# Mixer: the tanh of a tile kept in the PSUM bank of its projection

## What was changed

The SBUF tile `th` goes. The tanh of a tile is written into the PSUM bank that its projection was in, the final multiplication reads it there, and a projection waits for the final multiplication (`final`) of the tile two before it. On ScalarE the tanh of a convolution tile stands at the head of its unit; for a gate tile the value is copied first, and the tanh then overwrites the bank in place. On VectorE the final multiplication stands ahead of the taps of the next tile. The lists of semaphores, with `gate_copied` added, are left out.

```diff
@@ -127,7 +127,6 @@
         xbc = b.sb("xbc", [P, 2, CONV, WIDTH])
         d_over_dt = b.sb("d_over_dt", [P, 2, H])
         gate = b.sb("gate", [P, 2, 4, GROUP])
-        th = b.sb("th", [P, 2, GROUP])
         decay = b.sb("decay", [P, 2, 2, 512])
         cb = b.sb("cb", [P, 2, G, Q])
         sums = b.sb("sums", [P, 2, 4, H])
...
@@ -379,10 +378,7 @@
                     if g == 0 and j % 4 == 0:
                         pe.wait_ge(w_lo_ready, j // 4 + 1)
 
-                    if tile >= 2 and (tile - 2) % 16 < CONV:
-                        pe.wait_ge(conv_read, CONV * ((tile - 2) // 16) + (tile - 2) % 16 + 1)
-                    if tile >= 2 and (tile - 2) % 16 >= CONV:
-                        pe.wait_ge(gate_read, 4 * ((tile - 2) // 16) + (tile - 2) % 16 - CONV + 1)
+                    wait(pe, final, tile - 1)
                     to_proj = ps_proj[:, tile % 2]
                     cols = slice(j * P, (j + 1) * P)
                     for k in range(KD):
@@ -484,7 +480,7 @@
             pe.wait_ge(x_lo_ready, 1)
             run(pe, body)
 
-            pe.wait_ge(gate_read, 4 * TILES)
+            pe.wait_ge(final, 16 * TILES)
             pe.wait_ge(mags_ready, 4)
             nc.tensor.matmul(ps_proj[:, 0, 0:3], ones[:], mags[:], start=True, stop=True).then_inc(mags_done, 1)
 
@@ -531,6 +527,15 @@
                 q, s = m // 4, m % 4
                 n = 16 * i + m
                 c = 4 * i + q
+                if 0 <= n + LEAD - 2 < UNITS and (n + LEAD - 2) % 16 < CONV:
+                    tile = n + LEAD - 2
+                    g, j = tile // 16, tile % 16
+                    if g == 0:
+                        act.wait_ge(conv_read, j + 1)
+                    else:
+                        act.wait_ge(spilt, CONV * (g - 1) + j + 1)
+                    wait(act, final, tile - 1)
+                    nc.scalar.activation(ps_proj[:, tile % 2], xbc[:, g % 2, j, 0:GROUP], ACT.Tanh).then_inc(th_ready, 1)
                 if inside(i, 4, q, CHUNKS):
                     act.wait_ge(stage_done, n + 1)
                     wait(act, diag_done, n - 1)
@@ -568,15 +573,6 @@
                         nc.scalar.activation(cb[:, sl].rearrange("z (k a) s -> z k a s", a=2)[:, :, odd],
                                              ps_misc[:, 0:4 * Q].rearrange("z (k s) -> z k s", k=4),
                                              ACT.Copy).then_inc(cb_ready, 1)
-                if 0 <= n + LEAD - 2 < UNITS and (n + LEAD - 2) % 16 < CONV:
-                    tile = n + LEAD - 2
-                    g, j = tile // 16, tile % 16
-                    if g == 0:
-                        act.wait_ge(conv_read, j + 1)
-                    else:
-                        act.wait_ge(spilt, CONV * (g - 1) + j + 1)
-                    wait(act, final, tile - 1)
-                    nc.scalar.activation(th[:, tile % 2], xbc[:, g % 2, j, 0:GROUP], ACT.Tanh).then_inc(th_ready, 1)
                 if 0 <= n + LEAD < UNITS:
                     tile = n + LEAD
                     g, j = tile // 16, tile % 16
@@ -596,9 +592,10 @@
                         z = j - CONV
                         wait(act, final, tile - 1)
                         wait(act, gated, 4 * (g - 1))
-                        nc.scalar.activation(th[:, tile % 2], projected, ACT.Tanh, bias=z_b[:, z:z + 1], scale=0.5)
                         nc.scalar.activation(gate[:, g % 2, z], projected, ACT.Identity,
-                                             bias=z_b[:, z:z + 1], scale=0.5).then_inc(gate_read, 1)
+                                             bias=z_b[:, z:z + 1], scale=0.5).then_inc(gate_copied, 1)
+                        act.wait_ge(gate_copied, 4 * g + z + 1)
+                        nc.scalar.activation(projected, projected, ACT.Tanh, bias=z_b[:, z:z + 1], scale=0.5).then_inc(gate_read, 1)
                 if inside(i, 4, q + 1, CHUNKS):
                     sl = (q + 1) % 2
                     if s == 1:
@@ -751,6 +748,16 @@
                     assemble(q % 2, 0)
                 if inside(i, 4, q + 1, CHUNKS) and s >= 2:
                     update_state((q + 1) % 2, s - 2, c + 1)
+                if 0 <= n + LEAD - 2 < UNITS:
+                    tile = n + LEAD - 2
+                    g, j = tile // 16, tile % 16
+                    if j < CONV:
+                        v.wait_ge(th_ready, CONV * g + j + 1)
+                        to = xbc[:, g % 2, j, 0:GROUP]
+                    else:
+                        v.wait_ge(gate_read, 4 * g + j - CONV + 1)
+                        to = gate[:, g % 2, j - CONV]
+                    nc.vector.scalar_tensor_tensor(to, ps_proj[:, tile % 2], 1.0, to, ALU.add, ALU.mult).then_inc(final, 1)
                 if 0 <= n + LEAD - 1 < UNITS and (n + LEAD - 1) % 16 < CONV:
                     tile = n + LEAD - 1
                     g, j = tile // 16, tile % 16
@@ -782,16 +789,6 @@
                         wait(v, st_done, 2 * (c + 1))
                         nc.vector.tensor_tensor(x_dec[:], turned, sums[:, sl, 1, :, None].broadcast_to([P, H, HP]),
                                                 ALU.mult).then_inc(xdec_ready, 1)
-                if 0 <= n + LEAD - 2 < UNITS:
-                    tile = n + LEAD - 2
-                    g, j = tile // 16, tile % 16
-                    if j < CONV:
-                        v.wait_ge(th_ready, CONV * g + j + 1)
-                        to = xbc[:, g % 2, j, 0:GROUP]
-                    else:
-                        v.wait_ge(gate_read, 4 * g + j - CONV + 1)
-                        to = gate[:, g % 2, j - CONV]
-                    nc.vector.scalar_tensor_tensor(to, th[:, tile % 2], 1.0, to, ALU.add, ALU.mult).then_inc(final, 1)
                 if inside(i, 4, q - 1, CHUNKS):
                     if s == 0:
                         slot, t0 = in_group(c - 1)
```

More of the change, by code:

```diff
@@ L152, in mixer_phase @@
         ps_misc = b.ps("ps_misc", [P, 512])
-        (init, x_hi_ready, x_lo_ready, proj_done, begun, conv_read, gate_read, spilt, taps, th_ready, final, spill_clear,
+        (init, x_hi_ready, x_lo_ready, proj_done, begun, conv_read, gate_copied, gate_read, spilt, taps, th_ready, final, spill_clear,
          decay_done, exp_done, g_ready, diag_done, assembled, sums_done, sums_ready, xt_done, blocks_ready, xdec_ready,
@@ L156, in mixer_phase @@
          y_ready, yt_done, gated, yg_hi_ready, yg_lo_ready, out_done, bn_done, stat_done, stage_done, stage_read, out_read, inverse_ready, d_ready, mags_ready, mags_done, limits_ready) = (b.sem(n) for n in (
-            "init x_hi_ready x_lo_ready proj_done begun conv_read gate_read spilt taps th_ready final spill_clear "
+            "init x_hi_ready x_lo_ready proj_done begun conv_read gate_copied gate_read spilt taps th_ready final spill_clear "
             "decay_done exp_done g_ready diag_done assembled sums_done sums_ready xt_done blocks_ready xdec_ready "
```

## What the kernel has to compute

```python
xBCzA = jnp.einsum('bld,ed->ble', input_, in_proj_w)
xBC = xBCzA[..., :CONV_DIM]
z = xBCzA[..., CONV_DIM:CONV_DIM + D_INNER]
y = jax.lax.conv_general_dilated(xt, conv1d_weight, (1,), [(KSIZE - 1, 0)], feature_group_count=CONV_DIM, ...)
xBC = jax.nn.silu(jnp.transpose(y + conv1d_bias[None, :, None], (0, 2, 1)))
...
y_ssm = ssd_chunk_scan(x_in * dt[..., None], -dt, Bm, Cm, CHUNK)
yf = (y_ssm + Du).reshape(b, L, D_INNER)
out = jnp.einsum('bld,ed->ble', yf * jax.nn.silu(z + z_bias), out_proj_w)
```

## Baseline

| | |
|---|---|
| median of 3 runs | 805.64 us (804.89 to 827.05) |
| span of the profiled execution, slowest core (core 6) | 800.9 us |
| busy over the span | PE 636.8 us (80%), DVE 580.1 (72%), ACT 364.6 (46%), POOL 341.9 (43%) |
| 120 to 180 us | of 60 us: PE 50.9, DVE 51.0, ACT 33.1, POOL 35.0; granted clock 0.94 |
| 240 to 300 us | of 60 us: PE 54.6, DVE 49.8, ACT 36.3, POOL 37.5; granted clock 0.94 |
| tanh of a convolution tile on ScalarE (x48) | 616 to 637 ns |
| final multiplication of a convolution tile (x48) | 677 to 4036 ns, median 684 |
| one tap on VectorE (x144) | 733 to 755 ns |

### Its profile

How to read it: one execution, slowest core, us unless ns; L and a number is a source line. 1 busy time by engine, 2 the same in 40 slices (tenths; PEclk the granted TensorE clock), 3 DMA queues, 4 the chain that set the end, 5 groups by cost and what they waited for, 6 DMA issues and landing times. The chain is left out here.

```text
span 800.9 us, 14355 instructions; the slowest of 8 cores (787.8 to 800.9 us)
## 1 busy us (share of the span) xinstructions
PE 636.8 (80%) x5258; PEld 501.8 (63%) x5258; DVE 580.1 (72%) x1203; ACT 364.6 (46%) x649; POOL 341.9 (43%) x303
## 2 busy tenths in 40 slices
PE   5756987899688998889877459986897867398992
PEld 5534655667566776666655348876797654377882
DVE  2865799968999689987676387874895576635555
ACT  3744664566355665545553034441685501241220
POOL 4742555565645664545778030000444225212231
PEclk9977999989799898989999569997998878678998
DMA  8101000000000000004000230002441000000000
GB/s 252 56 15 31 6 10 13 13 11 12 4 14 12 11 14 5 12 12 128 16 14 16 67 108 1 1 1 55 135 126 62 1 2 1 5 1 0 1 1 27
DMA packets 32197, 25.48 MB, mean 32 GB/s; under 512 B 16264, under 2 KB 29252, under 8 KB 32128
## 3 DMA queue, kind: packets, MB, share of 16 engines
q1 hardware_dynamic: 30512, 22.97, 10.1%
q10 hardware_dynamic: 1616, 1.61, 0.7%
HBM read 23.24 MB, written 1.31 MB: 31 GB/s over the span
## 5 line engine op out<-in xcount | busy, mean ns | idle before, releaser
L702 POOL TENSOR_TENSOR mix_decay<-mix_decay,mix_cb 128x512 f32<-128x512 f32 x128 | 167.8, 1334 | 40.6 <-ACT mix_cb L568 24.1
L770 DVE SCALAR_TENSOR_TENSOR mix_xbc<-mix_ps_proj,keep_small,mix_xbc 128x512 f32<-128x512 f32 x144 | 108.0, 750 | 15.7 <-ACT mix_xbc L593 11.4
L561 ACT ACTIVATE mix_decay<-mix_ps_decay 128x1024 f32<-128x1024 f32 x64 | 65.7, 1026 | 46.4 <-PE mix_ps_decay L353 44.4
L306 PE MATMUL mix_ps_misc<-mix_decay,mix_x_blocks 128*32 128x128 f32 x1024 | 44.3, 294 | 38.3 <-DVE all_u L830 30.4
L73 PE MATMUL mix_ps_proj<-keep_x_hi,keep_w_hi 128*128 128x512 f32 x128 | 64.2, 502 | 13.0 <-DVE mix_xbc L770 9.8
L306 PEld LDWEIGHTS mix_ps_misc<-mix_decay,mix_x_blocks 128*32 128x32 f32 x1024 | 26.2, 114 | 50.6 <-issue 41.7
L74 PE MATMUL mix_ps_proj<-keep_x_lo,keep_w_hi 128*128 128x512 f32 x128 | 54.6, 427 | 0.0
L794 DVE SCALAR_TENSOR_TENSOR mix_xbc<-mix_th,mix_xbc 128x512 f32<-128x512 f32 x48 | 47.9, 998 | 8.8 <-ACT mix_th L579 8.8
L75 PE MATMUL mix_ps_proj<-keep_x_hi,keep_w_lo 128*128 128x512 f32 x128 | 54.0, 422 | 0.0
L593 ACT ACTIVATE mix_xbc<-mix_ps_proj,keep_small 128x512 f32<-128x512 f32 x48 | 37.2, 776 | 30.8 <-PE mix_ps_proj L75 30.8
L853 DVE TENSOR_TENSOR mix_state<-mix_state,mix_sums 64x256 f32<-64x256 f32 x64 | 38.3, 599 | 17.8 <-PE mix_ps_off L448 16.5
(11 more groups left out here) (403 smaller groups left out, 1911.0 us busy)
## 6 DMA issues: line engine op xcount, KB each, us to landing
sum_gu_raw<-w_gate_up SPq DMA_DIRECT2D x8, 512.0 KB, 4.5
keep_mov<-parts_scratch SPq DMA_DIRECT2D x192, 4.0 KB
all_u<-x_groups SPq DMA_DIRECT2D x4, 512.0 KB, 9.5
mix_xbc<-w_proj SPq DMA_DIRECT2D x4, 512.0 KB, 10.3
mix_x_res<-x SPq DMA_DIRECT2D x16, 128.0 KB, 2.0
sum_d_raw<-w_down SPq DMA_DIRECT2D x8, 256.0 KB, 4.9
keep_stat<-parts_scratch SPq DMA_DIRECT2D x96, 8.0 KB
mix_xbc<-w1T SPq DMA_DIRECT2D x1, 768.0 KB, 6.6
```

The costliest lines, as they stand in the source:

```text
L306: mm = nc.tensor.matmul(stage[32 * k:32 * k + 32, t * P:(t + 1) * P], x_blocks[:, q % 2, h:h + 2].rearrange("z h b p -> z (h b p)"), decay ...
L561: nc.scalar.activation(decay[:, m % 2], ps_decay[:], ACT.Exp).then_inc(exp_done, 1)
L702: mm = nc.gpsimd.tensor_tensor(d4[:, t], d4[:, t], cb[:, sc % 2, g:g + 1, :].broadcast_to([P, 8, Q]), ALU.mult)
L770: mm = nc.vector.scalar_tensor_tensor(to, ps_proj[:, tile % 2], conv_w[:, j, 3 - d:4 - d], to, ALU.mult, ALU.add)
```

## On the chip

New time over old: 1.0612, so slower.

The changed kernel takes 854.03 us (median of 5 runs) against 805.64 us before: ratio 1.0612, 95% interval 1.0585 to 1.0640. It is 6% slower. The profiled execution's span is 849.8 us on its slowest core, core 3.

The account below looks back on a forecast made before the run. The prediction had TensorE and VectorE taking turns, both busy for most of 105 to 382 us. Its terms -5 + 23 + 4 = +22, less 3 for the clock, gave +19: 824 us, range 802 to 842.

Parts of the forecast that it names:

- +4 us: First 12 tiles, without scan work: tanh 0.63 and multiplication 0.75 enter the two-bank loop, 0.7 us a tile less hidden loads.
- +23: Tiles beside the scan: projections wait for the final multiplication behind the state update; 2 us a chunk stay, over 11.5 chunks.
- The second of the two waits worked out there: Next unit's projection, started at 180.80, could start only at 182.9, after state addition ending 182.05 and multiplication: 2.1 us later.
- -5 us: VectorE's final multiplication, reading tanh from PSUM, nears 750 ns from 998: 12 us plus some 3, about a third on the path.
- -3 us: Whole kernel: the clock may rise with the added idle time, taking 3 us off the +22.
- The way named in which it would not be slower: VectorE paces every unit, projections have slack and VectorE's 15 us come off instead: 791 us.

## Review

### Why the prediction was wrong

The forecast was 824 us (802 to 842), +19; measured was 854, +48. The direction was right, the size too small by more than half.

**The main cause.** A PSUM bank is now held until the final multiplication, and that multiplication stands late in the in-order programs: on VectorE behind the assembly of the output and the state update, and in the first stretch its tanh stands on ScalarE behind the next tile's first tap. TensorE's idle time ahead of projections rose from 13.0 to 69.5 us on core 6. The kernels with one thing altered were timed beside a kernel before of 802.9 us, where the changed kernel's ratio of 1.0612 gives 852.1. With the hold taken away, the new order kept and the tanh in SBUF the kernel took 818.2 us; with the hold kept and the tanh in SBUF 889.0. With the hold and the tanh in PSUM kept and only the order altered in those two places it took 799.4 us, ratio 0.9951 to before. So neither the hold by itself nor the tanh in PSUM makes the loss, but the hold together with the place of the work that ends it. No run has this last order without the hold, so what the held bank still costs there is open.

**The step that failed first: "+4 us" for the first 12 tiles.** The prediction took tanh and multiplication as an addition of 1.4 us to a loop that two banks share, 0.7 us a tile less what loads hide. Measured on core 6 were 15.1 us. The loop isn't shared in that way: the tanh of a tile stood in ScalarE's program behind the first tap of the next tile, which waits for that tile's projection, which waits for the multiplication before. One tile went round in 5.1 to 7.4 us in seven of the first eight intervals. With the tanh moved ahead of that first tap for tiles 0 to 10, and nothing else, the first gate tile came at 70.4 us instead of 84.6 and the kernel took 841.6 us; seven of the eight intervals were 3.7 or 3.8 us. With the loop open the cost over the kernel before is near what was forecast: 0.9 us on core 6, 6.6 by the median of the eight cores (73.3 for 66.7 us).

**The step put at nothing: the new order.** The prediction counts the hold and the faster multiplication, and no cost for putting tanh and multiplication at other places. With the new order, the tanh in SBUF and no hold the kernel took 15 us more than before. In that run, from 105 to 400 us on core 6, the multiplication took 1071 ns for 974 and the state multiplication 686 for 558: 35 x 0.097 + 48 x 0.128 = 9.5 us of VectorE. That this is the way in which the order costs was not isolated, nor whether ScalarE's order or VectorE's has the greater part; it is read from these rows only.

**The scan's stretch: the waits were right, the sum too low.** Forecast were 4 us of wait a chunk in steps 2 and 3, 46 us in all, half of it idle already: +23, and with the faster multiplication +18. (The second of the two waits worked out there is 2.0 us by its own terms: 182.05 + 0.75 = 182.80, not 182.9.) Measured on core 6 were 18.7 + 22.4 = 41.1 us of wait, and the idle time ahead of the scan products that the residual addition ended fell by 22 us, so this much came as forecast; but the stretch became 34.3 us longer. By the median of the eight cores it took 304.9 us before, 319.0 in the new order without the hold and 338.8 in the changed kernel: 14 us came with the order alone, and some 20 with the hold, if the two may simply be subtracted. With the multiplication moved ahead of the assembly and the state update the kernel took 814.3 us, 38 less than 852. That is more than the hold's part, and the rows show why it may be: the state multiplication, on two SBUF operands, took 714 ns in the mean on core 6 in the changed kernel (599 before; on core 3 once 4.04 us for a pair) and 556 ns with the multiplication ahead of it.

**"-5 us" for the faster multiplication: too small.** The multiplication fell from 998 to 686 ns. With the projection waiting for it, its operand in PSUM is worth 37 us: 889.0 us with the tanh in SBUF against 852.1.

**"-3 us" for a clock that rises with idle time: the wrong sign.** The mean granted clock of core 6 fell from 0.890 to 0.867. The same 384 projection matmuls were busy for 189.8 us after (66.8 + 61.0 + 62.0) and 172.8 before (64.2 + 54.6 + 54.0). How much of the 48 us is the clock's alone was not isolated.

The way named in which it would not be slower, that VectorE paces every unit and its saved time comes off, did not come to pass in the change: VectorE's busy time did fall by 15.5 us on core 6, but its idle time rose with TensorE's. With both orders mended the kernel took 799.4 us, 4 under the kernel before; that this is VectorE's saved time was not tested.

### What to carry to other kernels

Before a buffer is held longer, follow the whole loop from its release to its release through the programs of all engines, item by item; an item of another tile that stands ahead of the releasing one belongs to the loop, and two buffers give little more than one if the order closes the loop after one tile. What releases a scarce buffer goes to the head of its unit on each engine, as long as its inputs are ready there. A new order has a price of its own, 15 us here, and wants its own term. An operand moved from SBUF to PSUM can be a real gain on VectorE beside a busy GpSimd, so a change that loses may be worth reordering before it is dropped.

### What the runs showed of the hardware

A VectorE operation on 128x512 with both inputs in SBUF took 677 to 4036 ns (48 times, before), the same with one input in PSUM 619 to 693 ns (48 times, after); the taps, with one input in PSUM, never left 733 to 755 ns. The Trainium skill, SBUF — State Buffer, section "SBUF: two separate sides", says that an operation of VectorE with two SBUF inputs and one of GpSimd that reads SBUF exclude each other for the whole instruction. By that rule the loser waits for a whole operation, and the trace agrees: the pair of state multiplications that began with GpSimd's 2.37 us subtraction at 234.72 us, and ran on beside its decay multiplication at 237.04, took 4.04 us instead of 0.86. What the operations left in this contest lose went with the order of work and not with where the tanh lay: the state multiplication took 722 ns in the new order with the tanh in SBUF, 714 with it in PSUM (599 before), and 556 with the final multiplication moved ahead of it. GpSimd's decay multiplication took 1334 ns before, 1320 in the new order with the tanh in SBUF and 1281 with it in PSUM (all core 6).

A tanh written to PSUM was shorter than one written to SBUF: with its input in SBUF 582 to 604 ns against 616 to 637, and with its input in the projection's bank 662 ns, in place, against 687.
